# Tail of a vision tower: who copies the last probabilities, where unread matmuls stand, and what the norm, the router and the experts' bias ask of each engine

## The edit

In the last head, VectorE in place of ScalarE copies the transposed probabilities of half 0 out of PSUM. The unread matmuls stand as 3, 1, 1 and 1 in four places where they stood as 1 and 2 in two. The second norm takes its mean off with one matmul by `ident - ones64`; ScalarE squares straight from PSUM, and VectorE copies the centred values out afterwards in place of subtracting. VectorE sums the four images before the router, which then needs one matmul for each tile of positions in place of four. The experts' bias is made once for all images by two matmuls and added to the residual by VectorE, in place of one wide matmul in each half's output.

```diff
...
         ones64 = sb("ones64", [D, D])
+        centre = sb("centre", [D, D])
         four = sb("four", [1, 128])
...
         h2 = part(sp_sb[:], [128, 2 * EP, 2, T])
+        xs = part(sp_sb[:], [D, 2, T])
         rqs = sb("rqs", [128, NB, 2, 6])
...
             nc.gpsimd.memset(rqa[:], 1.0)
+            tt(centre[:], ident[0:D, 0:D], ones64[:], ALU.subtract).then_inc(s.cen_ready, 1)
             nc.gpsimd.memset(one1[:], 1.0)
...
                 act.wait_ge(s.pt_done, 2 * h + a + 1)
+                if h == H - 1:
+                    act.wait_ge(s.pt_ready, 2 * H - 1)
                 nc.scalar.copy(pt0[:, b2], ps[:, q, 0:2 * TILE].rearrange("p (b i) -> p b i", b=2))
...
                 act.wait_ge(s.lm_xc, a + 1)
-                nc.scalar.activation(lnw[:, 1, lo:hi], lnw[:, 0, lo:hi], ACT.Square).then_inc(s.lm_sq, 1)
+                nc.scalar.activation(lnw[:, 1, lo:hi], ps[0:D, 4 + a, 0:2 * T], ACT.Square).then_inc(s.lm_sq, 1)
 
...
             prob_exps(H - 1, 1)
-            probs_out(H - 1, 0, TAIL_BANK[0])
             preload_sqrt(5)
...
 
-            def centre_lm(a):
-                lo, hi = HALF_T[a]
-                dve.wait_ge(s.lm_mean, a + 1)
-                nc.vector.tensor_tensor(lnw[:, 0, lo:hi], rest[:, lo:hi], ps[0:D, 4 + a, 0:2 * T], ALU.subtract).then_inc(s.lm_xc, 1)
-
             def scale_lm(a):
...
 
+            def centred_in(a):
+                lo, hi = HALF_T[a]
+                dve.wait_ge(s.lm_sq, a + 1)
+                link(nc.vector.tensor_copy(lnw[:, 0, lo:hi], ps[0:D, 4 + a, 0:2 * T]))
+
+            def batch_sum(a):
+
+                lo = HALF_T[a][0]
+                dve.wait_ge(s.lm_out, a + 1)
+                pair = nc.vector.tensor_tensor(xs[:, a], xl[:, lo:lo + T], xl[:, lo + T:lo + 2 * T], ALU.add)
+                if a == 0:
+                    link(pair)
+                else:
+                    link(pair)
+                    nc.vector.tensor_tensor(xs[:, 1], xs[:, 0], xs[:, 1], ALU.add).then_inc(s.moe_sum, 1)
+
+            def last_probs_out(a):
+                n1, q, b2 = T - TILE, TAIL_BANK[a], slice(2 * a, 2 * a + 2)
+                dve.wait_ge(s.pt_done, 2 * (H - 1) + a + 1)
+                nc.vector.tensor_copy(pt0[:, b2], ps[:, q, 0:2 * TILE].rearrange("p (b i) -> p b i", b=2))
+                nc.vector.tensor_copy(pt1[:, b2], ps[:, q, 2 * TILE:2 * T].rearrange("p (b i) -> p b i", b=2))
+                nc.vector.tensor_copy(pt2[:, b2], ps[0:n1, q + 1, 0:2 * n1].rearrange("p (b i) -> p b i", b=2)).then_inc(s.pt_ready, 1)
+
             normed_kv(H - 1)
...
             prob_sums(H - 1, 0)
+            last_probs_out(0)
             to_residual(H - 1, 0, TAIL_BANK[0])
...
             residual_fir(0)
-            dve.wait_ge(s.res_fir, 1)
-            centre_lm(0)
+            centred_in(0)
             scale_lm(0)
             residual_fir(1)
-            dve.wait_ge(s.res_fir, 2)
-            centre_lm(1)
+            batch_sum(0)
+            centred_in(1)
             scale_lm(1)
+            batch_sum(1)
 
...
             nc.vector.tensor_tensor(lg[:, 2], lg[:, 1], lsum[:, 2].unsqueeze(2).broadcast_to([QT, 2, E_]), ALU.mult).then_inc(s.moe_gate, 1)
+            dve.wait_ge(s.moe_bo, 1)
+            for f, lo in enumerate(GTILES):
+                r = shaped(rest[:])[:, :, f * QT:min((f + 1) * QT, T)]
+                n = min((f + 1) * QT, T) - f * QT
+                nc.vector.tensor_tensor(r, r, ps[0:D, 4 + f, 0:n].unsqueeze(1).broadcast_to([D, NB, n]), ALU.add)
             dve.wait_ge(s.moe_gb, 1)
...
 
-            def mean_lm(a):
+            def centred(a):
                 lo, hi = HALF_T[a]
+                if a == 0:
+                    pe.wait_ge(s.cen_ready, 1)
                 pe.wait_ge(s.res_fir, a + 1)
-                mm(ps[0:D, 4 + a, 0:2 * T], ones64[:], rest[:, lo:hi], start=True, stop=True).then_inc(s.lm_mean, 1)
+                mm(ps[0:D, 4 + a, 0:2 * T], centre[:], rest[:, lo:hi], start=True, stop=True).then_inc(s.lm_xc, 1)
 
...
             def gate_logits():
-                pe.wait_ge(s.lm_out, 2)
+                pe.wait_ge(s.moe_sum, 1)
                 for f, lo in enumerate(GTILES):
                     y = ps[0:QT, 6, f * E_:(f + 1) * E_]
-                    for b in range(NB):
-                        mm(y, xl[:, b * T + lo:b * T + lo + QT], col("Wr", E_), start=(b == 0), stop=False)
+                    mm(y, xs[:, 1, lo:lo + QT], col("Wr", E_), start=True, stop=False)
                     last = mm(y, four[:, 0:QT], brm, start=False, stop=True)
...
 
+            def output_bias():
+
+                pe.wait_ge(s.moe_gts, 1)
+                for f in range(2):
+                    lo, hi = f * QT, min((f + 1) * QT, T)
+                    last = mm(ps[0:D, 4 + f, 0:hi - lo], bom, gt[:, lo:hi], start=True, stop=True)
+                last.then_inc(s.moe_bo, 1)
+
             def gate_spread():
...
                 y = ps[0:D, 4 + a, 0:2 * T]
-                mm(y, bom, gt[:].unsqueeze(1).broadcast_to([E_, 2, T]), start=True, stop=False)
                 for p in range(EP):
...
                     pe.wait_ge(s.moe_w2g, u + 1)
-                    last = mm(y, wom[:, p, 0:D], h2[:, u].rearrange("p b t -> p (b t)"), start=False, stop=(p == EP - 1))
+                    last = mm(y, wom[:, p, 0:D], h2[:, u].rearrange("p b t -> p (b t)"), start=(p == 0), stop=(p == EP - 1))
                 last.then_inc(s.moe_y, 1)
...
                 values(H - 1, a, TAIL_VW[a])
-            keep_busy(1, 4)
+            keep_busy(3, 4)
             for a in range(2):
                 turn_probs(H - 1, a, TAIL_BANK[a])
+                keep_busy(1, 4)
                 output(H - 1, a, TAIL_BANK[a])
-            keep_busy(2, 4)
+            keep_busy(1, 4)
             normed_turned(0)
...
             totals(1)
-            filtered(1, {TURN_K: lambda: totals_out(1), MEAN_K: lambda: mean_lm(0), VAR_K: lambda: var_lm(0), SPREAD_K: lambda: spread_lm(0)})
+            filtered(1, {TURN_K: lambda: totals_out(1), MEAN_K: lambda: centred(0), VAR_K: lambda: var_lm(0), SPREAD_K: lambda: spread_lm(0)})
             pe.wait_ge(s.in_moe_w, 16 * 5)
...
             layer1(1)
-            mean_lm(1)
+            centred(1)
             layer1(2)
...
             layer1(7)
+            output_bias()
             gate_spread()
```

More of the change, by code:

```diff
@@ L116 @@
 lt_stat lt_std lt_nrm lt_turned lt_shifted
-lm_mean lm_xc lm_sq lm_var lm_std lm_rinv lm_spread lm_out
+cen_ready lm_xc lm_sq lm_var lm_std lm_rinv lm_spread lm_out
 pk_m pk_mc xz_ready unit_done unit_out first_done next_done cut_es z_done z_out z_stored z_in s0_done s0_out
@@ L125 @@
 bn_sd bn_rec bn_ready
-moe_log moe_nm moe_le moe_gate moe_gt moe_gts moe_gb moe_h1 moe_a1 moe_h2 moe_a2 moe_w2g moe_y out_ready
+moe_log moe_nm moe_le moe_gate moe_gt moe_gts moe_gb moe_bo moe_sum moe_h1 moe_a1 moe_h2 moe_a2 moe_w2g moe_y out_ready
 out_done
```

## What the kernel has to compute

```python
h = h + _L0_ffn_ref(_layernorm(h), ...)       # 8 heads; the last head's attention is in the tail
h = h + _L1_attn_ref(_layernorm(h), ...)      # 40 taps, the total of each row, W1, W2, bias
h = h + _L1_ffn_ref(_layernorm(h), ...)

def _layernorm(x, axis=-1, eps=1e-05):
    m = jnp.mean(x, axis=axis, keepdims=True)
    v = jnp.var(x, axis=axis, keepdims=True)
    return (x - m) / jnp.sqrt(v + eps)

def _L1_ffn_ref(x, Wr, br, W1, ..., Wo, bo):
    feat = jnp.mean(x, axis=0)                # over the batch of 4
    w = jax.nn.softmax(feat @ Wr + br, axis=-1)
    h = relu(_bn(jnp.einsum('bfd,edh->bfeh', x, W1) + b1))
    h = relu(_bn(jnp.einsum('bfeh,ehk->bfek', h, W2) + b2))
    y = jnp.einsum('bfeh,ehd->bfed', h, Wo) + bo
    return jnp.einsum('bfed,fe->bfd', y, w)
```

## Baseline

| | before |
|---|---|
| median of 3 runs | 559.0 us (557.06 to 564.17) |
| the profiled execution's own time | 558.46 us |
| its span in the trace | 556.7 us |
| TensorE busy | 533.9 us (96%) |
| chain that ended last | TensorE 76%, VectorE 14%, ScalarE 5% |
| first output matmul of the last head, half 0 (L1490), starts | 495.71 us |
| first FIR matmul of half 0 (L1541) on the chain, starts | 506.06 us |
| last matmul (L1607) on the chain ends | 553.53 us |

### Profiler output for the unedited kernel

One profiled execution on the slowest core, in us unless ns is written; L12 is line 12 of the kernel. 1 busy time (PEld: TensorE's weight loads), 2 busy tenths in 40 slices (PEclk: granted clock), 3 DMA queues, 4 the chain that ended last, 5 costly groups with the idle time before them and its releaser, 6 DMA issues.

```text
span 556.7 us, 8494 instructions
## 1 busy us (share of the span) xinstructions
PE 533.9 (96%) x2110; PEld 314.4 (56%) x2110; DVE 426.0 (77%) x1544; ACT 380.4 (68%) x879; POOL 446.2 (80%) x349
## 2 busy tenths in 40 slices
PE   4999799999999999999999999999999999969997
PEld 3557455555565556555655565565556555656552
DVE  3357788979988998999799989988987867653213
ACT  3325476877887869687877787787778686751261
POOL 5830698999999999999999999999999999700000
PEclk9975799999999999999999999999999999978998
DMA  7001987888889989998889899888988987000000
GB/s 242 1 2 57 328 266 283 287 307 307 267 284 282 310 278 305 301 343 308 274 279 308 283 296 286 302 282 278 291 301 277 283 275 246 4 1 1 0 1 14
DMA packets 50017, 125.79 MB, mean 226 GB/s; under 512 B 5760, under 2 KB 6480, under 8 KB 49968
## 3 DMA queue, kind: packets, MB, share of 16 engines
q1 hardware_dynamic: 49680, 124.96, 69.0%
q10 hardware_dynamic: 288, 0.30, 0.2%
HBM read 123.43 MB, written 1.80 MB: 225 GB/s over the span
## 4 chain that ended last, share of the span: by engine, by line
PE 76%; DVE 14%; ACT 5%; issue 3%; POOL 1%; DMA 1%; SPq 0%; DVEq 0%; ACTq 0%; POOLq 0%
PE ps L1423 51%; DVE rings L1047 6%; PE ps L1541 3%; PE ps L1334 2%; ACT ps L701 2%; PE ps L1460 1%; PE ps L1457 1%; PE ps L1490 1%; PE ps L1264 1%; PE ps L1469 1%; PE ps L1576 1%; PE ps L1568 1%; PE ps L1439 1%; PE ps L1607 1%; PE ps L1371 1%
## 5 line engine op out<-in xcount | busy, mean ns | idle before, releaser
L504 POOL TENSOR_TENSOR rings<-sp_sb,s0t 128x770 f32<-128x770 f32 x256 | 420.5, 1695 | 20.4 <-ACT s0t L622 17.7
L1423 PE MATMUL ps<-rings,tab_sb 128*128 128x384 f32 (+1 forms) x1024 | 361.6, 498 | 4.7 <-issue 3.1
L701 ACT ACTIVATE ps<-rings,eps_sb 128x384 f32<-128x384 f32 (+1 forms) x512 | 278.6, 576 | 85.1 <-DVE rings L1047 75.0
L1047 DVE SCALAR_TENSOR_TENSOR rings<-rings,ps 128x384 f32<-128x384 f32 (+1 forms) x512 | 260.3, 549 | 53.2 <-ACT ps L701 45.9
L1423 PEld LDWEIGHTS ps<-rings,tab_sb 128*128 128x128 f32 x1024 | 183.2, 190 | 140.3 <-DVE rings L1047 37.8
L939 DVE MATCH_REPLACE8 zbc<-zbc,kv 128x64 f32<-128x64 f32 x96 | 19.1, 207 | 0.0
L1334 PE MATMUL ps<-m_sb,x 64*128 64x256 f32 x48 | 18.1, 526 | 0.1
L935 DVE MAX8 zbc<-kv 128x8 f32<-128x64 f32 x96 | 15.8, 211 | 2.7 <-ACT kv L592 2.6
L768 ACT ACTIVATE sp_sb<-ps,bn 128x386 f32<-128x386 f32 x16 | 10.4, 669 | 8.9 <-PE ps L1568 4.9
L943 DVE MAX8 zbc<-zbc 128x8 f32<-128x64 f32 x98 | 16.1, 212 | 0.0
L1541 PE MATMUL ps<-s0t 128*128 128x386 f32 x44 | 16.1, 501 | 0.0
(11 more groups left out here) (298 smaller groups left out, 543.5 us busy)
## 6 DMA issues: line engine op xcount, KB each, us to landing
sp_sb<-s1d SPq DMA_DIRECT2D x256, 385.0 KB, 4.5
tab_sb<-in_table SPq DMA_DIRECT2D x64, 256.0 KB, 4.9
zbc<-zd SPq DMA_DIRECT2D x8, 384.5 KB, 5.8
s1d<-s0t SPq DMA_DIRECT2D x4, 385.0 KB, 5.0
s0t<-in_moe_w SPq DMA_DIRECT2D x5, 256.0 KB, 5.3
zbc<-in_pkw SPq DMA_DIRECT2D x1, 256.0 KB, 4.5
wqo_sb<-in_wqo SPq DMA_DIRECT2D x1, 256.0 KB, 4.7
const_sb<-in_const ACTq DMA_DIRECT2D x1, 224.5 KB, 3.7
```

Of the source, the lines that this page charges most:

```text
L504: tt(d_sb[:, c % ND], sp_sb[:, c % NS], s0r[:, h % 2], ALU.add).then_inc(s.dp_ready, 1)
L701: nc.scalar.activation(ps[:, a, 0:hi - lo], d_sb[:, c % ND, lo:hi], ACT.Exp, bias=eps_sb[:, 2:3]).then_inc(s.e_ready, 1)
L1047: nc.vector.scalar_tensor_tensor(w_sb[:, c % NW, lo:hi], d_sb[:, c % ND, lo:hi], 0.0, ps[:, a, 0:hi - lo], ALU.is_ge, ALU.mult).then_inc(s ...
L1423: last = mm(ps[:, 4 + a, 0:hi - lo], tab_sb[:, c // GRP, c % GRP], w_sb[:, c % NW, lo:hi], start=(c == 0), stop=(c == 2 * CH - 1))
```

## Measured

New time over old: 0.9859, so faster.

| | before | after |
|---|---|---|
| median | 558.62 us (6 runs, 556.85 to 564.17) | 549.95 us (6 runs, 548.08 to 551.81) |
| the profiled execution's own time | 558.46 us | 551.81 us |
| its span in the trace | 556.7 us | 550.0 us |
| last gather matmul ends | 488.07 us | 489.39 us |
| from there to the end of the span | 68.63 us | 60.61 us |

The ratio is 0.9859, with a 95% interval of 0.9825 to 0.9894: 1.4% faster, about 7.9 us. That is less than the 8.7 us between the medians, because the ratio leaves out executions in a slower state that a kernel is sometimes in, and two of the kernel before took 564 us. The two profiled spans differ by only 6.7 us because the part ahead of the tail, which the change hardly touches, was 1.32 us longer in the profiled execution of after.

What follows compares the result with a forecast made beforehand. The tail was taken as bound by TensorE's in-order list, its first part by the granted clock. Savings of 4.6 + 1.2 + 1.1 + 0.3 = 7.2 us from 559.0 gave 551.8 us, range 548.3 to 556.0.

Steps and rivals of the forecast that it cites:

- The attention: Last head's attention: three unread matmuls instead of one close most of the gap, full clock expected; FIR starts about 4.6 us earlier.
- VectorE's copies: Probabilities of half 0, last head: VectorE's copies let the output start about 0.5 us sooner.
- VectorE's chain to the normed values: From the output of half 0 to the normed values: takes 3.5 us and is the bound there.
- The router: Router: drops 6 of 8 matmuls over tokens, 12 of 16 records at about 0.10 us, 1.2 us off.
- The sum: Whole kernel: 4.6 + 1.2 + 1.1 + 0.3 = 7.2 us off.
- The second fall of the clock: Clock dip to 0.57 at 542 us: costs 1.5 us, may stay or go, counted at 0.3 us.
- The bias: Bias matmuls, 1.6 us on the chain: shrink to a quarter in columns, 1.1 us off.
- VectorE's two additions: VectorE's additions, forecast with the bias change: fall into a wait.
- The centring by a matmul: Second norm: costs TensorE the same and shortens a VectorE wait that TensorE mostly hides, 0 us.
- The strongest way to slower: Attention: narrow matmuls don't hold the clock, FIR begins at half clock, 3 us given back; about 561 us.

## Looking back

### Why the prediction was right, and where it was not

The main cause of the measured 1.4% is TensorE's granted clock. Two parts of the change keep it up: the unread matmuls that fill the waits of the last head's attention, and VectorE's batch sum, which takes 12 of 20 records of eight columns out of the router (a matmul has two records). With only the unread matmuls moved the kernel took 559.29 us (ratio to before 1.0051, 1.0014 to 1.0089); with the whole change but the router's four matmuls for each tile put back 557.65 us (0.9998, 0.9958 to 1.0038); with just those two parts 550.83 us (0.9903, 0.9865 to 0.9942); with the whole change 549.95 us (0.9859, 0.9825 to 0.9894).

That it is the clock shows in all executions, not only in the profiled ones. As the level is 0.50 or 1.00, the time at half clock is the span times twice what its mean granted clock lacks to 1, with the part ahead of the tail included. Its median is about 46 us for the kernel before in one set of runs and 42 us in the other, 45 us with only the unread matmuls moved, 44 us with the router's four matmuls put back, and 27 us both with the two parts and with the whole change. By an estimate from these, 15 to 19 us less at half clock are worth 7.5 to 9.5 us of TensorE's work, and 7.9 us were measured.

The attention. The forecast was that three unread matmuls in place of one would close the gap without matmuls, that the clock would then stay up, that the unread matmuls would no longer hold up the turning of the normed values, and that the FIR would start 4.6 us earlier. The two profiled executions give 4.41 us (17.99 to 13.58 us after the last gather matmul), with the granted clock at 1.00 where it had been at 0.50 for about 10 us. Undoing just the two extra matmuls in the first wait, which are on no path, made it 552.66 us and brought a fall to 0.50 of 6.8 us. Even so its FIR started 2.55 us earlier than in the kernel before, so only 1.86 of the 4.41 us hang on those two matmuls and the clock they keep up. The rest goes with the order of the calls, since in the kernel before two unread matmuls of 2.87 us stood between the normed values and their turning, and with VectorE's copies. The Trainium skill, "TensorE: Matmul & The Clock Gate", in its Part 1 on the HAM clock gate, says that the clock is set by how busy TensorE has been recently, and gives the gate the two states 1.2 and 2.4 GHz. The trace of that kernel agrees: the level was 0.50 or 1.00, and it fell behind a stretch in which TensorE had been busy 1.27 of 3.00 us.

VectorE's copies. A lead of 0.5 us was forecast; putting them back on ScalarE moved the output of half 0 and the FIR by 0.63 us each and gave 550.55 us (0.9892, 0.9835 to 0.9949), too close to 549.95 us for the times to tell apart. VectorE's chain to the normed values, forecast at 3.5 us and as the next limit, took 3.46 us (497.57 to 501.03), and the turning waited for it.

The router. This is the step that failed: "The router drops 6 of its 8 matmuls over tokens: 12 of 16 records at about 0.10 us on the chain, 1.2 us". As durations on the chain that was nearly right, 1.04 us between the two profiles. As a price it was wrong by far: with the four matmuls for each tile put back, the kernel lost 7.7 us at the median. In the profiled execution of that kernel the clock fell to 0.50 right behind the router and stayed there for 17 us, which makes the tail 8.73 us longer, 1.04 of it the matmuls. One unread matmul of 384 columns between the router's two tiles, more work, brought it from 557.65 to 552.02 us (by the ratios to the kernel before, 0.9998 to 0.9926, 4 us), and the tail of its profiled execution from 69.34 to 63.77 us. So the price of the eight-column matmuls is what they do to the clock and not their own microseconds. In the 17 us at half clock TensorE counted as busy 4.00 of 4 us in every stretch. The Trainium skill, "TensorE: Matmul & The Clock Gate", under "HAM oscillation — how this bites in real kernels", lays such falls to gaps in which TensorE waits between bursts of matmuls. Here the only gap near the router was 0.59 us, the matmuls from there to the fall stood back to back, and the changed kernel had a gap of 0.58 us at the same place and no fall. Where the two differ the trace decides: no longer gap was needed here.

The sum. The prediction added four terms as if each stood alone. They don't: with the unread matmuls moved alone the FIR started 3.78 us earlier in the profiled execution (its tail was 3.82 us shorter), but at the median nothing was gained. That its slower executions lose the time behind the router isn't seen in a trace, since the only trace is of its fastest one; their listed clocks show some 10 us more at half clock, and adding the batch sum brings 559.29 down to 550.83 us, which points there. So it is in part luck that the sum came near the measured time: it holds because both parts were in the change. The batch sum alone on the kernel before was not tried, so what it brings without the moved matmuls, and whether it needs them, is open.

The second fall of the clock, in the experts' second layer, was priced at 1.5 us and counted at 0.3, since I had nothing to tell whether it stays. It went, and 1.25 us with it. That is most of the difference between the 7.2 us forecast and the 8.0 us between the two profiled tails. Why it went isn't shown: with one unread matmul in the first wait instead of three, the instructions from the FIR on were the same, and the fall of 3.4 us was there. So the instructions of a stretch don't settle by themselves whether the clock falls behind them, and a single trace can't say which part of the change took this fall away.

The bias. Forecast 1.1 us; the outputs take 1.72 us less and the two new matmuls 0.47 us, so 1.25 us. VectorE's two additions (1.02 us) lay in its wait, and the second layer started no later. The centring by a matmul was forecast at 0, and from the first FIR matmul to the experts' first layer both kernels take the same: 19.88 and 19.87 us.

The strongest way to slower was that narrow matmuls let the clock fall in the attention all the same. Its 561 us doesn't follow from the terms it names: 559.0 plus 3 less 2.3 is 559.7. As a mechanism it was right in the wrong place: the attention with its unread matmuls held, but the router, left as it was, would have cost all that was gained.

### What to carry to other kernels

Where TensorE's clock changes inside a stage, price an instruction by what it does to the clock behind it as well as by its duration, and test parts of a change together, since one part's gain may show only when another has removed the next fall. Try moving sums of small matmuls onto an engine that waits, or putting one wide matmul among the narrow ones; both paid here. Judge by the median and the clock of many executions, since one trace can show a fall that its twin doesn't. Take the length of the touched stage from the trace, not the whole span, when the untouched part varies by several us.

### What the runs showed of the hardware that I had not expected

- A fall to half clock lasts very differently: 3.4 us in the second layer of the kernel before, 6.8 us when the first wait of the last head's attention had one unread matmul instead of three, 10 us in the attention of the kernel before, 17 us behind the router with four matmuls for each tile, although TensorE was busy all through those 17 us.
- In the kernel before, the same router brought no fall within 5 us, and one of 3.4 us later; with the tail ahead of it at full clock it brought 17 us. But with only the unread matmuls moved, the tail ahead of it was at full clock too, and the profiled execution had just 3.4 us. What decides it, these runs don't tell.
- Four traces have a fall of 3.4 us in the second layer, and each begins within 0.3 us of the end of the gate-spread matmuls over 8 partitions. Three others have these matmuls and no fall.
- One unread wide matmul, 0.84 us on the chain in the midst of the router, bought back 5.6 us of the tail in the profiled executions and 4 us by the ratios to the kernel before (0.9998 and 0.9926).
